# Sandwich layer on 8 cores: first scores of a quad issued in front of the transposed maxima, and the last quad's value products grouped in pairs

## The chip, the cores and the metric

One Trainium2 chip, 8 cores, one program on all of them. The time is device microseconds (us) of the slowest core. Engines: PE (TensorE) with its weight loads PEld, DVE (VectorE), ACT (ScalarE), POOL (GpSimd), SP (SyncE, which issues the DMAs).

## What is computed

A transformer layer of attention and a mixture of experts, each between two layer norms:

```python
x = x + layernorm(attn(layernorm(x)))      # x: 2 x 1024 x 128
x = x + layernorm(ffn(layernorm(x)))
# attn: 16 heads of 64, one shared key/value head, a null key in front, causal
#   sim = q k^T / 8 ; softmax over the keys ; out = p v ; out @ Wout
# ffn: softmax gate over 8 experts, the 2 best kept, swiglu experts, plus a shared swiglu
```

## The kernel before

Each core has 256 queries of one batch entry (every fourth) and all its 1024 keys. Heads are worked on four at a time, a **quad**: 4 heads x 256 queries = 1024 columns, quads 0 to 3. For each quad the scores are made transposed (keys on partitions, columns of queries in the free dimension), in **steps**: 6 in quad 0 (steps 0 to 5), 5 each in quads 1 and 2 (6 to 10, 11 to 15), 6 in quad 3 (16 to 21). In the text a step within its quad is "pos" 0, 1, ...

What PE issues for a step, in one hand-written order:

- `score(s)` (L813): the high parts of keys and queries (`high`, L838), then the low ones (`low`, L842), the causal mask (L866) and, at the last step, the edge key (L870 to L872). The rows of `q_hi` that hold the queries' maxima ride in the low products, so these must be ready before any `low`. At pos 0 all high products come first, then the wait for `rows_ready`, then the low ones. `score(s)` waits for the exponentials of step s-2 (two banks of scores).
- ACT makes the exponentials (L663 into `psums`, L670 into `probs`, three slots) and at pos 0 copies the finished heads (`take_heads`, L602).
- `weigh(s)` (L880): probabilities times values, 64-wide outputs in two column halves of the array (L894, L901). POOL (DVE for steps 18 to 20) adds the probabilities up in `psums` (`add_up`, L420), which for a quad can begin only when the product of its first tile has been issued.
- `make`: work for the next quad. `maximum_unit` (L795), 14 units for each quad, numbered 0 to 13 here: scores with queries on partitions, whose maxima DVE takes (L1194, L1198). When all 14 are done, DVE's `whole_maxima` (L1205) allows `turn_maxima` (L803, "mt"), a transposition on PE; DVE's `spread_rows` (L1219) then writes the two halves of the rows that `low` needs. `denominators` (L809, "den"): column sums of the previous quad, 64-wide, which DVE turns into reciprocals and multiplies into the heads (`normalize`, L1223). `queries` (L780, "q"): the queries of the quad after the next, made in quads 0 and 1, rounded by ACT (L580) and completed by DVE (`low_queries`, L1183).

All products of `make` share three banks of `misc` in the cyclic order of the list `uses`: the n-th use waits until DVE has read the one three before it (`take`, L758). DVE works through the same list in order, but for den, which it takes last in a quad (in quad 0 the q). In quad 1 it first makes two sums (L1320, L1322).

In the last quad `denominators_of_block(0)` ("den0") and `(1)` ("den1") each sum half of the columns; den1 waits for DVE's first transposition of den0 (`den_turned`, L1227, in `normalize_block(0)`), which DVE does only after its additions of steps 18 to 20. `project` (L942) is the output projection. After it come the norms, the gate and 24 pieces of the hidden layer with POOL's scaling (L546).

Of the kernel before, what the change touches and what calls it, by code (L numbers as in the profile page):

```python
# [61 lines left out]
def sandwich_layer(nc, x_own, x_keys, wq, wide_f, wide_b, wout, w_up, sw2, w2, select, out):  # L62
# [11 lines left out]
    QUADS = HEADS // QH  # L74
# [27 lines left out]
    steps, place, start = [], [], []  # L102
# [8 lines left out]
    S, NPB, QB = len(steps), 3, 3  # L111
    start.append(S)

    LQ = start[QUADS - 1]
    WEIGH_AT = [(0,), (), (1, 2), (), (3, 4)]
    BLOCK_STEPS = 2

    def total(parts):
# [33 lines left out]
    for g in range(KB):  # L152
        seen = P * (g + 1) + 2
        n = -(-seen // CH)
# [12 lines left out]

    WARM = (16, 3, 3, 8)
    WARM_LOADED, WARM_UNITS = (0, 4, 8), (4, 7, 8)
    FILL = {0: ["max"] * 4, 1: ["max"] * 4 + ["q"], 2: ["max"] * 5, 3: ["max", "den", "mt"], 4: []}  # L170

    def fill_of(q):
        if q == QUADS - 1:
            return {0: [("den", q - 1, 0)]}
        made, count = {}, 0
        for pos, kinds in (FILL if q else FIRST_FILL).items():
            made[pos] = []
            for kind in kinds:
                if kind == "den":
                    if q > 0:  # L180
                        made[pos].append(("den", q - 1, 0))
                elif kind == "q":
                    if q + 2 < QUADS:
                        made[pos].append(("q", q + 2, 0))
                else:
                    made[pos].append((kind, q + 1, count if kind == "max" else 1))
                    count += kind == "max"
        assert count == U
        return made
# [3 lines left out]
    uses = [("max", 0, i) for i in range(U)] + [("q", 1, 0), ("mt", 0, 1)]  # L193
# [2 lines left out]
        for pos, made in sorted(fill_of(q).items()):  # L196
            uses += made

    uses += [("o", QUADS - 1, 1), ("den", QUADS - 1, 0), ("proj", QUADS - 1, 0)]
    use_no = {u: n for n, u in enumerate(uses)}  # L200


# [8 lines left out]
    with ExitStack() as ctx:  # L211
# [545 lines left out]
        def _(pe):  # L757
# [52 lines left out]
                                   start=True, stop=True, skip_group_check=True)  # L810
                mm.then_inc(den_filled, 1)

            def score(s):  # L813
                q, parts = steps[s]
                par, pos = q % 2, place[s]
                if pos == 0:

                    pe.wait_ge(q_low, 2 * (q + 1))
                if q == 0 and pos in (0, BLOCK_STEPS):
                    pe.wait_ge(q_copied, 1 if pos == 0 else 2)  # L820
                if s >= 2:

                    pe.wait_ge(probs_ready, s - 1)
                    if edge_groups(s - 2):
                        pe.wait_ge(edge_ready, edges_after[s - 2])

                at, made = 0, []
                for kb, t0, t1 in parts:

                    end, col, masked = at + QH * (t1 - t0), QH * t0, t0 == GQ * kb  # L830
                    while at < end:
                        n = min(end, (at // CH + 1) * CH) - at

                        made.append((kb, step_cols(s)[:, at:at + n], slice(col, col + n), masked, at % CH == 0))
                        at, col, masked = at + n, col + n, False

                def high(kb, dst, cols, masked, first):
                    pe.matmul(dst, k_hi[:, kb * P:(kb + 1) * P], q_split[:, q % QB, cols], start=first, stop=False,  # L838
                              skip_group_check=True)

                def low(kb, dst, cols, masked, first):
                    return pe.matmul(dst, k_lo[:, kb * P:(kb + 1) * P], q_hi[:, par, cols], start=False, stop=True,  # L842
                                     skip_group_check=True)

                second = any(t1 > P for _, _, t1 in parts)
                if pos == 0 or s in (BLOCK_STEPS, LQ + BLOCK_STEPS):

                    for part in made:
                        high(*part)
                    if q == 0:  # L850
                        pe.wait_ge(kv_low, 1 if pos == 0 else 2)
                    else:
                        pe.wait_ge(q_moved[q - 1], 16)
                    for part in made:

                        pe.wait_ge(rows_ready, 2 * q + (2 if part[2].stop > COLS // 2 else 1))
                        mm = low(*part)
                else:
                    if pos == 1:
                        pe.wait_ge(rows_ready, 2 * q + (2 if second else 1))  # L860
                    for part in made:
                        high(*part)
                        mm = low(*part)
                for _, dst, _, masked, _ in made:
                    if masked:
                        mm = pe.matmul(dst[:, 0:P], identb, maskt, start=False, stop=True, skip_group_check=True)  # L866
                if edge_groups(s):
                    e0, e1 = (QH * g for g in edge_groups(s))
                    dst, last = step_cols(s)[0:KB, at:at + e1 - e0], slice(GQ * e0 + GQ - 1, GQ * e1, GQ)
                    pe.matmul(dst, k_hi[:, P:N + 1:P], q_split[:, q % QB, last], start=True, stop=False)  # L870
                    pe.matmul(dst, k_lo[:, P:N + 1:P], q_hi[:, par, last], start=False, stop=True)
                    mm = pe.matmul(dst, identb[0:KB, 0:KB], maske[0:KB, e0:e1], start=False, stop=True,  # L872
                                   skip_group_check=True)
                mm.then_inc(scores_ready, 1)
# [5 lines left out]
            def weigh(s):  # L880
                q, parts = steps[s]
                pe.wait_ge(probs_ready, s + 1)
                if place[s] == 0 and q:

                    pe.wait_ge(o_copied, q)
                bank = o_ps[:]
                if s >= LQ + BLOCK_STEPS:
                    bank = take(("o", q, 1)) if s == LQ + BLOCK_STEPS else O_LAST
                off = 0
                for kb, t0, t1 in parts:  # L890
                    w, dst = QH * (t1 - t0), slice(QH // 2 * t0, QH // 2 * t1)
                    src = probs[:, step_no[s] % NPB, off:off + w] if kb else psums[:, q % 2, QH * t0:QH * t1]
                    for odd in range(2):
                        mm = pe.matmul(bank[odd * DH:(odd + 1) * DH, dst], v_sb[:, kb, :], parity_of(src, odd),  # L894
                                       start=kb == 0 and (t0 == 0 or q == QUADS - 1), stop=False, skip_group_check=True)
                    off += w if kb else 0
                if edge_groups(s):
                    pe.wait_ge(edge_ready, edges_after[s])
                    g0, g1 = edge_groups(s)
                    for odd in range(2):  # L900
                        mm = pe.matmul(bank[odd * DH:(odd + 1) * DH, P // 2 * g0 + GQ - 1:P // 2 * g1:GQ], v_edge[:],  # L901
                                       edge_of(q, g0, g1, odd), start=False, stop=False, skip_group_check=True)
                mm.then_inc(av_done, 1)
# [113 lines left out]
            def make(q, pos, part):  # L1017
                for kind, of, i in fill_of(q).get(pos, [])[part]:
                    if kind == "q":
                        queries(of)  # L1020
                    elif kind == "max":
                        maximum_unit(of, i)
                    elif kind == "mt":
                        turn_maxima(of)
                    else:
                        denominators(of)

            for s, (q, _) in enumerate(steps):
                pos, last = place[s], s == start[q + 1] - 1
                if last:  # L1030

                    make(q, pos, slice(None))
                if s + 1 < S and s + 1 >= BLOCK_STEPS:
                    score(s + 1)
                if not last:
                    make(q, pos, slice(0, 2))
                for n in WEIGH_AT[pos] if 0 < q < QUADS - 1 else (pos,):
                    if BLOCK_STEPS <= start[q] + n < S - 1:
                        weigh(start[q] + n)
                if not last:  # L1040
                    make(q, pos, slice(2, None))
                if s == LQ + BLOCK_STEPS:
                    denominators_of_block(0).then_inc(den_filled, 1)

                    take(("proj", QUADS - 1, 0))
                    pe.wait_ge(wout_centered, 1)
                    pe.wait_ge(o_done, QUADS - 1)
                    project(0, range(PAIRS - 2))
# [463 lines left out]
```

## Time and profile before

| | |
|---|---|
| median of 3 runs | 125.98 us (125.81 to 125.98) |
| the profiled execution, its own time | 125.95 us |
| its span, slowest core | 124.2 us (cores: 122.7 to 124.2) |
| granted clock of the cores | 0.988 to 1.000 |
| PE busy, share of the span | 116.0 us, 93% |
| DVE | 90.8 us, 73% |
| POOL | 80.0 us, 64% |
| ACT | 77.4 us, 62% |

The span runs from the first to the last instruction of a core; 1.75 us of the execution's time lie outside it. Matmuls are pipelined, and the duration in a row includes the tail of a product; the distance from one start to the next tells what it costs PE.

### The profile page before, as it was taken

Reading aid. Unit: us, or ns where it says so; the run is one execution under the profiler, and the core shown is the slowest. Engines: PE = TensorE matmul, PEld = TensorE weight load, DVE = VectorE, ACT = ScalarE, POOL = GpSimd, SP = SyncE. Lnnn points to the kernel's source line nnn. Section 1 sums busy time; section 2 is a strip of 40 time slices with the busy share of each in tenths; the row PEclk is TensorE's granted clock in tenths of the full one; section 3 lists DMA queues with packets and bytes.
Section 4 is the critical chain, followed back from the end, with each engine's and each line's share of the span. In section 5 each row is a group of like instructions: output and inputs, shape, how many; then the busy total and the mean of one; then the engine's idle time right before and its main releaser. Section 6 shows DMA issues by size and latency. Waiting matters only on the chain.

```text
span 124.2 us, 2357 instructions; the slowest of 8 cores (122.7 to 124.2 us)
## 1 busy us (share of the span) xinstructions
PE 116.0 (93%) x795; PEld 83.2 (67%) x795; DVE 90.8 (73%) x251; ACT 77.4 (62%) x166; POOL 80.0 (64%) x82
## 2 busy tenths in 40 slices
PE   6998999999999999999999999999899999999960
PEld 2345667676846666276564566788499999988940
DVE  5586498887869668755757994685558498999923
ACT  4047895838498573059564633275857999965681
POOL 7012980698999999945899257087270899957700
PEclk9999999999999999999999999999999999999997
DMA  3899999147122250400000000000000000000001
GB/s 86 182 241 304 236 339 360 70 123 186 24 39 90 35 176 0 87 0 5 0 0 0 0 0 5 3 0 0 0 5 0 0 0 0 5 3 0 0 0 42
DMA packets 4463, 8.21 MB, mean 66 GB/s; under 512 B 412, under 2 KB 3676, under 8 KB 4324
## 3 DMA queue, kind: packets, MB, share of 16 engines
q1 hardware_dynamic: 4452, 8.07, 24.1%
q8 instruction: 6, 0.10, 0.4%
q14 instruction: 5, 0.04, 0.1%
HBM read 7.15 MB, written 0.13 MB: 59 GB/s over the span
## 4 chain that ended last, share of the span: by engine, by line
PE 70%; POOL 12%; issue 6%; DVE 5%; ACT 4%; POOLq 1%; DVEq 0%
PE o_ps L894 12%; POOL probs L546 12%; PE misc L795 10%; PE misc L951 8%; PE scores L842 8%; PE scores L838 7%; PE scores L1104 4%; PE misc L894 3%; PE misc L809 2%; PE misc L780 2%; PE scores L951 2%; DVE q_hi L1219 2%; PE misc L942 2%; PE scores L866 2%; PE misc L803 1%
## 5 line engine op out<-in xcount | busy, mean ns | idle before, releaser
L420 POOL TENSOR_TENSOR psums<-psums,probs 128x512 f32<-128x512 f32 (+6 forms) x27 | 30.0, 1110 | 9.2 <-issue 3.4
L670 ACT ACTIVATE probs<-scores 128x512 f32<-128x512 f32 (+3 forms) x20 | 15.3, 768 | 14.7 <-PE scores L866 7.3
L546 POOL TENSOR_TENSOR probs<-probs,comb_wide 128x256 f32<-128x256 f32 x22 | 18.5, 876 | 6.6 <-ACT comb_wide L741 4.5
L1194 DVE CUSTOM_DVE_ANT_0 misc<-misc,wideb_sb 128x258 f32<-128x258 f32 (+2 forms) x32 | 14.6, 471 | 8.0 <-PE misc L795 7.9
L481 POOL TENSOR_TENSOR wu_lo<-wu_raw,wu_hi 128x752 fp32r<-128x752 f32 x8 | 14.3, 1796 | 3.4 <-ACT wu_hi L585 3.4
L838 PE MATMUL scores<-q_split,keys_both 128*128 128x512 f32 (+3 forms) x48 | 15.9, 363 | 0.0
L1410 DVE TENSOR_TENSOR q_split<-probs,q_hi 128x256 fp32r<-128x256 f32 (+1 forms) x24 | 14.9, 644 | 1.2 <-ACT q_hi L729 1.2
L842 PE MATMUL scores<-q_hi,keys_both 128*128 128x512 f32 (+3 forms) x48 | 15.1, 353 | 0.7 <-DVE q_hi L1219 0.6
L1198 DVE TENSOR_REDUCE m_part<-misc 128x1 f32<-128x384 f32 (+2 forms) x24 | 12.9, 552 | 0.8 <-PE misc L795 0.7
L795 PE MATMUL misc<-keys_both,q_split 128*128 128x258 f32 (+5 forms) x42 | 11.6, 362 | 0.6 <-DVE m_part L1194 0.6
L894 PE MATMUL o_ps<-probs,v_sb 128*64 128x256 f32 (+6 forms) x108 | 12.0, 352 | 0.0
L729 ACT ACTIVATE q_hi<-probs 128x256 fp32r<-128x256 f32 (+1 forms) x24 | 9.6, 418 | 3.0 <-POOL probs L546 3.0
L842 PEld LDWEIGHTS scores<-q_hi,keys_both 128*128 128x128 f32 x48 | 8.9, 188 | 3.0 <-issue 1.6
L663 ACT ACTIVATE psums<-scores 128x512 f32<-128x512 f32 (+1 forms) x6 | 4.4, 742 | 10.3 <-PE scores L866 6.4
L951 PE MATMUL misc<-key_scale 128*128 128x512 bf16 x31 | 9.9, 491 | 1.0 <-POOL eps_sb L470 1.0
L1104 PE MATMUL scores<-xo_hi,wu_hi 128*128 128x256 f32 (+1 forms) x46 | 9.7, 291 | 0.8 <-DVE probs L1404 0.4
L1404 DVE TENSOR_TENSOR probs<-xk_sb,scores 128x256 f32<-128x256 f32 (+1 forms) x23 | 9.2, 411 | 1.4 <-ACT xk_sb L718 1.4
L838 PEld LDWEIGHTS scores<-q_split,keys_both 128*128 128x128 f32 x48 | 8.6, 188 | 2.0 <-issue 0.8
L894 PEld LDWEIGHTS o_ps<-probs,v_sb 128*64 128x64 f32 x108 | 6.5, 136 | 4.7 <-issue 2.9
L795 PEld LDWEIGHTS misc<-keys_both,q_split 128*128 128x128 f32 x42 | 6.6, 189 | 4.3 <-issue 2.4
L718 ACT ACTIVATE xk_sb<-scores 128x256 f32<-128x256 f32 (+1 forms) x23 | 8.6, 381 | 1.1 <-DVE probs L1404 0.8
L1104 PE MATMUL scores<-xo_hi,wu_lo 128*128 128x256 f32 (+1 forms) x46 | 9.1, 279 | 0.0
(195 smaller groups left out, 262.0 us busy)
## 6 DMA issues: line engine op xcount, KB each, us to landing
wu_raw<-w_up SPq DMA_DIRECT2D x8, 376.0 KB, 6.3
down_w<-w SPq DMA_DIRECT2D x1, 1408.0 KB, 13.2
q_hi<-q_split SPq DMA_DIRECT2D x3, 256.0 KB, 5.2
wout_sb<-wout SPq DMA_DIRECT2D x1, 512.0 KB, 8.9
heads_out<-select SPq DMA_DIRECT2D x1, 504.0 KB
psums<-wq SPq DMA_DIRECT2D x1, 384.0 KB, 6.6
xk_sb<-x_keys SPq DMA_DIRECT2D x2, 128.0 KB, 2.8
xk_sb<-x_keys SPq DMA_DIRECT2D x1, 256.0 KB, 4.9
```

What stands on the lines that cost most here:

```text
L420: eng.tensor_tensor(acc, acc, probs[:, step_no[s] % NPB, off:off + w], ALU.add).then_inc(summed, 1)
L481: pool.tensor_tensor(wu_lo[:, :, chunk(c)], wu_raw[:, c % NRAW, :, :], wu_hi[:, :, chunk(c)].bitcast(F32), ALU.subtract).then_inc(up_low, 1)
L546: pool.tensor_tensor(hidden[0:rows, i % NH, :], hidden[0:rows, i % NH, :], comb_wide[0:rows, gate, :], ALU.mult).then_inc(scaled, 1)
L670: done = act.activation(probs[:, step_no[s] % NPB, 0:total(parts) - first], step_cols(s)[:, first:total(parts)], ACT.Exp)
L795: mm = pe.matmul(bank[:, 0:n], queries_now[:, g * P:(g + 1) * P], k_hi[:, c0:c0 + n], start=True, stop=True)
L838: pe.matmul(dst, k_hi[:, kb * P:(kb + 1) * P], q_split[:, q % QB, cols], start=first, stop=False, skip_group_check=True)
L842: return pe.matmul(dst, k_lo[:, kb * P:(kb + 1) * P], q_hi[:, par, cols], start=False, stop=True, skip_group_check=True)
L894: mm = pe.matmul(bank[odd * DH:(odd + 1) * DH, dst], v_sb[:, kb, :], parity_of(src, odd), start=kb == 0 and (t0 == 0 or q == QUADS - 1), s ...
L951: pe.matmul(bank.rearrange("p (j n) -> p j n", j=CH // P), some, some.unsqueeze(1).broadcast_to([P, CH // P, P]), start=True, stop=True, s ...
L1104: mm = pe.matmul(up_bank(i)[0:rows, m, :], weights[:, m, c0:c0 + rows], tokens[:], start=m == 0 and weights is wu_hi and tokens is xo_hi, ...
L1194: dve.tensor_tensor_reduce(out=bank, in0=bank, in1=maskn[:, 3 * P + 2 - n:], scale=1.0, scalar=LOWEST, op0=ALU.add, op1=ALU.max, accum_out ...
L1410: dve.tensor_tensor(hidden_lo[0:rows, i % NHS, :], hidden[0:rows, i % NH, :], hidden_hi[0:rows, i % NHS, :].bitcast(F32), ALU.subtract).th ...
```

## The change

Five things: (1) in quads 1 and 2 the last step's `make` runs inside the next `score`, between its high and its low products; "mt" and "den" move there, in this order (before: den, mt, and then the whole next score). (2) In quad 0 the value product of the last step goes to the same place; its mt stays in front. (3) The units are dealt out anew: 5, 3, 5, 1 over pos 0 to 3 in place of 4, 4, 5, 1, and at pos 2 three of them, not two, come ahead of the value products. (4) In the last quad the value products are issued as {0, 1} after the score of step 2, {2}, and {3, 4} after the score of step 5, in place of one after each score; den of quad 2 moves from pos 0 to pos 1. (5) den0 moves from pos 2 to the end of pos 4, right ahead of den1, and its use of a bank goes behind that of the projection.

```diff
+    WEIGH_LAST = [(), (0, 1), (2,), (), (3, 4), ()]
-    FILL = {0: ["max"] * 4, 1: ["max"] * 4 + ["q"], 2: ["max"] * 5, 3: ["max", "den", "mt"], 4: []}
+    FILL = {0: ["max"] * 5, 1: ["max"] * 3 + ["q"], 2: ["max"] * 5, 3: ["max"], 4: ["mt", "den"]}
+    UNITS_AHEAD = 3
...
         if q == QUADS - 1:
-            return {0: [("den", q - 1, 0)]}
+            return {1: [("den", q - 1, 0)]}
...
-    uses += [("o", QUADS - 1, 1), ("den", QUADS - 1, 0), ("proj", QUADS - 1, 0)]
+    uses += [("o", QUADS - 1, 1), ("proj", QUADS - 1, 0), ("den", QUADS - 1, 0)]
...
-            def score(s):
+            def score(s, meanwhile=None):
...
                     for part in made:
                         high(*part)
+                    if meanwhile:
+                        meanwhile()
...
-                if last:
-
+                ahead = UNITS_AHEAD if 0 < q < QUADS - 1 and pos == 2 else 2
+
+                def weigh_steps():
+                    for n in (pos,) if q == 0 else (WEIGH_AT if q < QUADS - 1 else WEIGH_LAST)[pos]:
+                        if BLOCK_STEPS <= start[q] + n < S - 1:
+                            weigh(start[q] + n)
+
+                if last and q == 0:
                     make(q, pos, slice(None))
-                if s + 1 < S and s + 1 >= BLOCK_STEPS:
-                    score(s + 1)
-                if not last:
-                    make(q, pos, slice(0, 2))
-                for n in WEIGH_AT[pos] if 0 < q < QUADS - 1 else (pos,):
-                    if BLOCK_STEPS <= start[q] + n < S - 1:
-                        weigh(start[q] + n)
-                if not last:
-                    make(q, pos, slice(2, None))
+                    score(s + 1, weigh_steps)
+                elif last and q < QUADS - 1:
+                    score(s + 1, lambda: make(q, pos, slice(None)))
+                    weigh_steps()
+                elif not last:
+                    if s + 1 >= BLOCK_STEPS:
+                        score(s + 1)
+                    make(q, pos, slice(0, ahead))
+                    weigh_steps()
+                    make(q, pos, slice(ahead, None))
+                if s == S - 2:
+                    denominators_of_block(0).then_inc(den_filled, 1)
                 if s == LQ + BLOCK_STEPS:
-                    denominators_of_block(0).then_inc(den_filled, 1)
-
                     take(("proj", QUADS - 1, 0))
```

## Rows read from the trace of the kernel before

**Rows 1.** Busy time of the engines in the last quad (windows)

```profile
70.40:84.00 13.60, 13.60 (x121) 9.63 (x121) 9.93 (x19) 5.67 (x12) 6.90 (x6) 1.00 0.01 2
```

**Rows 2.** Timeline of PE, handover from quad 0 to 1: start, duration, instruction

```profile
34.83 0.39 PE L803 MATMUL misc<-wide_sb,m_all 128*8 128x128 f32 x2
...
36.08 1.01 PE L842 MATMUL scores<-q_hi,keys_both 128*128 128x512 f32 x2 [0.20 <-DVE q_hi L1219]
...
37.09 0.66 PE L894 MATMUL o_ps<-probs,v_sb 128*64 128x192 f32 x8
...
37.90 0.50 PE L838 MATMUL scores<-q_split,keys_both 128*128 128x512 f32 x1
```

**Rows 3.** Timeline of DVE, 35 to 51 us

```profile
35.25 1.29 DVE L1219 TENSOR_TENSOR q_hi<-misc,wide_sb 8x512 fp32r<-8x512 f32 x2 [1.13 <-PE misc L803]
...
39.27 0.42 DVE L1322 TENSOR_REDUCE x_sum<-x_sb 128x2 f32<-128x256 f32 x1
39.73 0.30 DVE L1194 CUSTOM_DVE_ANT_0 misc<-misc,wideb_sb 128x130 f32<-128x130 f32 x1
...
39.94 0.47 DVE L1194 CUSTOM_DVE_ANT_0 misc<-misc,wideb_sb 128x258 f32<-128x258 f32 x1
...
44.95 1.41 DVE L1183 TENSOR_TENSOR q_split<-misc,q_split 64x512 fp32r<-64x512 f32 x2 [0.89 <-ACT q_split L580]
...
49.63 0.42 DVE L1194 CUSTOM_DVE_ANT_0 misc<-misc,wideb_sb 128x258 f32<-128x258 f32 x1
...
50.15 0.18 DVE L1205 TENSOR_REDUCE m_all<-m_part 128x8 f32<-128x24 f32 x1
```

**Rows 4.** Timeline of PE, quad 1

```profile
40.91 0.39 PE L838 MATMUL scores<-q_split,keys_both 128*128 128x512 f32 x1
...
43.30 0.98 PE L780 MATMUL misc<-early 128*128 128x256 f32 x6
...
45.85 1.95 PE L894 MATMUL o_ps<-probs,v_sb 128*64 128x448 f32 x16
```

**Rows 5.** Timeline of PE, handover from quad 1 to 2

```profile
49.15 0.38 PE L795 MATMUL misc<-keys_both,q_split 128*128 128x258 f32 x1
49.47 1.08 PE L809 MATMUL misc<-psums,key_scale 128*64 128x512 f32 x4
50.48 0.39 PE L803 MATMUL misc<-wide_sb,m_all 128*8 128x128 f32 x2
...
51.73 1.01 PE L842 MATMUL scores<-q_hi,keys_both 128*128 128x512 f32 x2 [0.21 <-DVE q_hi L1219]
...
52.75 1.51 PE L894 MATMUL o_ps<-probs,v_sb 128*64 128x320 f32 x12
```

**Rows 6.** Timeline of PE, quad 2, units 4 to 7

```profile
58.47 0.66 PE L795 MATMUL misc<-keys_both,q_split 128*128 128x258 f32 x3
59.42 0.45 PE L795 MATMUL misc<-keys_both,q_split 128*128 128x384 f32 x1 [0.29 <-DVE m_part L1194]
59.70 0.39 PE L838 MATMUL scores<-q_split,keys_both 128*128 128x512 f32 x1
```

**Rows 7.** Timeline of PE, handover from quad 2 to 3

```profile
64.71 0.38 PE L795 MATMUL misc<-keys_both,q_split 128*128 128x258 f32 x1
...
68.10 1.51 PE L894 MATMUL o_ps<-probs,v_sb 128*64 128x320 f32 x12
```

**Rows 8.** Timeline of PE, last quad, start of the score of step 19

```profile
73.99 0.50 PE L838 MATMUL scores<-q_split,keys_both 128*128 128x512 f32 x1
74.33 0.39 PE L842 MATMUL scores<-q_hi,keys_both 128*128 128x512 f32 x1
74.56 0.39 PE L838 MATMUL scores<-q_split,keys_both 128*128 128x512 f32 x1
```

**Rows 9.** Timeline of DVE, last quad, first transposition of the denominators

```profile
81.16 0.44 DVE L1227 STREAM_TRANSPOSE den_t<-misc 128x256 f32<-128x256 f32 x1
```

**Rows 10.** Timeline of POOL, last quad, additions of step 16

```profile
72.50 1.54 POOL L420 TENSOR_TENSOR psums<-psums,probs 128x384 f32<-128x384 f32 x2 [3.43 <-issue]
```

## The prediction

> **What bounds the kernel now.** I read the table of busy times first, then the stretches, then the timelines of PE and DVE side by side around each place that the diff touches, and the chain of waits last. PE is busy 93% of the span and the chain that ended last runs through it up to the up-projections, so up to about 90 us whatever takes PE's time sets the end. In the last quad PE is busy 13.60 of 13.60 us while DVE, ACT and POOL have a third or more free [rows 1]: there is no wait to win there, only cost of issue. The waits of PE stand in two kinds of places. One is the handover between quads: PE turns the maxima, issues the next high products, and then stands before the low ones until DVE has spread the rows [rows 2, 5, 7]. The other is the run of four units in quads 1 and 2, where the bank rotation makes unit 7 wait for DVE [rows 6]. Behind 84 us everything (norms, gate, hidden pieces with POOL's scaling) hangs on the projection, so a shift at the projection should reach the end whole.
>
> I follow one number through the quads: how much earlier PE is than before, at matching points. Durations are starts to starts.
>
> **Handover 0 to 1.** Before: mt at 34.83, low products from 36.08 to 37.09, value product of step 5 to 37.90, then score 7 [rows 2]. After: high products end about 35.6 (0.31 of mt, two times 0.23), the value product's 0.81 follows, then two low products of 0.23 and the mask. DVE's spreading, 1.29 from 35.25, ends at 36.54 [rows 3], just when the first low product starts; the second needs it and comes later. Score 7 starts at about 37.0: 0.85 earlier. ACT had step 5's exponentials long before, so the value product brings no new wait.
>
> **Quad 1.** Nothing of the 0.85 survives, I think. DVE makes its two sums until 39.7 whatever PE does, and takes unit 0 at 39.73 and unit 1 from 39.94 to 40.47 [rows 3]. Unit 4 is now in front of score 8 and takes unit 1's bank, so it cannot start before 40.5; score 8 starts about 40.65 instead of 40.91 [rows 4]. The score takes 1.03 (2048 columns at 0.23 per 512, and the masks), unit 5 follows, DVE has it done at about 42.55, and q, which takes unit 5's bank, starts at 42.6 where it started at 43.30 [rows 4]: 0.7 earlier. Then comes a new wait. Unit 10 uses q's bank, and is now in front of the value products (three units ahead). That bank is free when DVE has completed the queries: before, q's start at 43.30 and DVE's end at 44.95 + 1.41 = 46.36 [rows 3], 3.1 later with the semaphore. So unit 10 can start at 42.6 + 3.1 = 45.7. PE needs for q, score 9 and units 8 and 9 the 2.55 between 43.30 and 45.85 [rows 4], less 0.15 for the change of width to the value products, and is there at 45.0. PE stands 0.7 us. Unit 10 and the change of weights' width take 0.35, the value products start at 46.05, against 45.85 [rows 4], and as unit 10 (0.18) no longer follows them, the quad ends where it ended. Gain so far: 0. Bounds: -0.3 if ACT is late with the queries, +0.7 if this bank wait is covered.
>
> **Handover 1 to 2.** Before: unit 13 at 49.15, den 49.47, mt 50.48, low 51.73, end 52.75, 3.60 in all [rows 5]. After, counted from unit 13's start A: its product lasts 0.38, then DVE needs 0.52 for the maximum and 0.18 for m_all (49.63 to 50.33) [rows 3] and a hand-over of 0.05: mt at A+1.15. PE has unit 13 (0.12) and the high products (0.47) in front of it and stands 0.5. This is the price of moving den away, which had covered DVE's work. Then mt 0.31, den with the change of width 1.2, first low product at A+2.75. DVE starts 0.42 behind mt (34.83 to 35.25) [rows 2, 3] and spreads for 1.29, so that the second low product starts at A+2.9 to 3.0; it and the mask give 3.4 to 3.5. I take 0.1 gained; bounds -0.2 (den's change of width both ways counted in full) and +0.35 (none).
>
> **Quad 2.** Before, units 4 to 7 took from 58.47 to 59.70, 1.23, with a wait recorded before unit 7 [rows 6]; their 1284 columns at 0.23 per 512 are 0.58. After, unit 4 comes behind unit 3 in front of score 13 and its bank is free (no sums on DVE in this quad, which idles before unit 2). Units 5 to 7 then wait for nothing: DVE has 1.03 of score to catch up. There is no q here, so unit 10's bank is unit 7's and long free. Gain 0.6; bounds 0 and 0.7.
>
> **Handover 2 to 3.** Before 3.39 from unit 13 at 64.71 to the value products at 68.10 [rows 7], less than the other since all first scores need only the first half of the rows. After: A+1.15 for mt, 0.31, den 1.2, low 0.53, masks 0.28: 3.47. I take -0.1; bounds -0.2 and +0.1. Gain at 68 us: 0.6.
>
> **Last quad.** Grouping leaves out two of six changes between 128-wide and 64-wide products. What one costs: the first high product after value products takes 0.34 to the next start, the following one 0.23 [rows 8], so leaving costs 0.11; entering, unit 13 with 258 columns (0.12 by length) took 0.32 before den's first product [rows 5], 0.1 to 0.2. That makes 0.22 a group, 0.45 for two (bounds 0.2 and 0.6). The Trainium skill ("TensorE: Matmul & The Clock Gate", Part 2, step 1) says that PE pulls the next weight load ahead of running matmuls, so that loading is hidden; by it a change of group would cost nothing and this term would be 0. Rows 8 and 5 speak against that here, so I keep 0.45.
>
> Against it stands a new wait. den0 now comes right before den1, and den1 may start only when DVE has transposed den0. Before, the transposition ran at 81.16 for 0.44 [rows 9] beside value products. Now PE has nothing between them: the tail of den0's last product and the hand-over (0.1), 0.44, and a hand-over back (0.05) are 0.6 (bounds 0.5 and 0.75).
>
> The other moves cost nothing, with this cover. den of quad 2 comes 1 us of score later, so DVE has its heads ready about 74.4; the projection asks at 75.3. If that cover went it would cost the difference. The value product of step 16 moves behind score 18, and POOL, which may not add before it, started at 72.50 and needed 1.54 [rows 10]; now it starts near 72.9 and is done at 74.5, when the scores of step 19, whose exponentials need that slot, are just ready. So at most 0.1 of ACT's time, which has 3 us of slack. DVE's additions of step 18 start at 75.7 rather than 76.31, and those of step 20 end near 79.8, before den0 at 81. ACT's exponentials of 19 and 20 are done before PE asks for them in the pair.
>
> **Sum.** 0 + 0.1 + 0.6 - 0.1 + 0.45 - 0.6 = 0.45 us earlier at the projection. Against the profiled execution's 125.95 (span 124.2 and 1.75 around it), itself within 0.03 of the median, that gives 125.5 us, 0.35% faster. No change to DMAs: the queries' move to `q_hi` waits for the score of the previous quad's end only and is issued long before.
>
> **Rivals.**
> 1. *Grouping is free of cost before, so nothing is won by it* (the rule above, and in rows 1 PE shows no idle time): 0.45 falls away, gain 0, 125.95. For it: weight loads overlap elsewhere. Against it: 0.34 against 0.23.
> 2. *The waits are softer than I think*: unit 10's wait is covered or the 0.85 of the first handover otherwise kept. Gain 0.45 + 0.7 = 1.15, 124.8. Against it: DVE's 3.1 us from q to its end are a chain through ACT and DVE that PE cannot shorten.
> 3. *Slower: turned maxima wait for a late DVE.* With den gone from in front of mt only the high products, 0.5, cover DVE. If DVE is still on units 11 and 12 when unit 13 is written, each handover grows by a unit's reduction, about 0.45. Two make 0.9: gain 0.45 - 0.9, or 126.4. It decides from 0.35 a handover on. Against it: DVE now gets unit 10 before the value products and has only two units left behind them, which it should finish just as unit 13 ends.
> 4. *No wait at den0*: had PE been late there anyway, 0.6 more: 124.9. The order in the code makes this unlikely.
>
> **How the numbers follow.** Forecast (gain 0.25 to 0.8) 0.42; rival 1 0.20; rivals 2 and 4 together 0.20; rival 3 0.14, leaving 0.04 for other losses. A measurement of this kernel tells 0.2%, 0.25 us, from no change. Faster: the forecast's 0.42 and 0.20, 0.62; same: rival 1 and its neighbourhood, 0.21; slower: 0.17. The range runs from 124.9, near rivals 2 and 4, to 126.1, which holds rival 1 and half of the lesser losses but not rival 3; what lies outside is about 0.1 on either side. The forecast's own range is 125.15 to 125.7.
>
> **What would show it.** In the changed profile: PE's wait for `rows_ready` gone at the first handover; score 7 near 37.0; a wait of 0.5 to 0.7 at the third unit ahead of the value products in quad 1 only, released by DVE L1183; waits of 0.5 at both later mt, released by m_all; no wait in quad 2's units; and 0.6 before den1, released by DVE L1227. Without the wait at unit 10, rival 2 holds; if mt starts more than 1.5 behind unit 13, rival 3; if the last quad without its wait is not shorter, rival 1.

## The result: 5% slower

Median 132.62 us (132.19 to 133.22, 4 runs) against 125.93 us before on the same chip; ratio 1.0535, 95% interval 1.0504 to 1.0566. The prediction was 125.5 us, with a range of 124.9 to 126.1.

The profiled execution took 133.22 us with a span of 131.4. The first rows to read in it are two of the page, the granted clock in 40 slices and DVE's additions (busy, then the mean of one in ns):

```profile
PEclk9999999999999999999999999755799999999999
...
L422 DVE TENSOR_TENSOR psums<-psums,probs 128x512 f32<-128x512 f32 (+1 forms) x5 | 8.7, 1737 | 1.7 <-POOL psums L422 1.3
```

Five additions that read two tensors of 512 columns or less take 1737 ns each, and TensorE's clock falls near 84 us, which it did nowhere before. The busy times by stretch, for the last quad and what follows (as in [rows 1]: length, then busy us and instructions of PE, PEld, DVE, ACT and POOL, then the granted clock, the DMA share and GB/s):

```profile
70.40:84.00 13.60, 10.79 (x91) 7.34 (x89) 11.02 (x11) 5.32 (x11) 9.32 (x6) 0.98 0.01 2
84.00:96.00 12.00, 10.31 (x60) 8.24 (x61) 5.80 (x18) 3.03 (x14) 0.17 (x1) 0.60 0.00 0
```

PE, busy 13.60 of 13.60 us before, is now busy 10.79. Its timeline from the last quad's first value products on:

```profile
67.71 1.51 PE L898 MATMUL o_ps<-probs,v_sb 128*64 128x320 f32 x12
...
78.81 1.73 PE L898 MATMUL misc<-probs,v_sb 128*64 128x256 f32 x16
80.37 0.60 PE L927 MATMUL misc<-psums,key_scale 128*64 128x256 f32 x4
80.91 0.28 PE L912 MATMUL misc<-probs_edge,key_scale 8*64 8x8 f32 x4
85.69 1.12 PE L927 MATMUL misc<-psums,key_scale 128*64 128x256 f32 x4 [4.50 <-DVE den_t L1238]
...
97.23 0.51 PE L1115 MATMUL scores<-xo_hi,wu_hi 128*128 128x256 f32 x2 [0.38 <-DVE xo_hi L1387]
```

den0 is over at 81.1, 0.7 ahead of the kernel before, which started den1 at 81.84. Then den1 waits 4.5 us for the transposition of den0. From den1 to the first up-projection it takes another 11.54 us, where before it took 8.21 (81.84 to 90.05), with the clock at 1.2 GHz in most of it. So the 7.2 us of span are 3.85 at den1 and 3.33 behind it.

Who holds DVE stands in the chain of work that ended last (start, us, what), and in POOL's timeline beside it:

```profile
76.16 2.18 DVE psums L422
...
78.46 0.70 DVE psums L422
...
79.18 2.80 DVE psums L422
...
82.11 2.62 DVE psums L422
...
84.75 0.42 DVE psums L422
85.18 0.37 DVE den_t L1238
```

```profile
73.24 1.89 POOL L422 TENSOR_TENSOR psums<-psums,probs 128x384 f32<-128x384 f32 x2 [3.99 <-ACT probs L672]
75.30 0.73 POOL L422 TENSOR_TENSOR psums<-psums,probs 128x256 f32<-128x256 f32 x1 [0.17 <-POOL psums L422]
75.98 1.79 POOL L483 TENSOR_TENSOR wu_lo<-wu_raw,wu_hi 128x752 fp32r<-128x752 f32 x1
78.96 2.46 POOL L534 TENSOR_TENSOR early<-down_w,early 128x1024 fp32r<-128x1024 f32 x1 [1.19 <-PE scores L876]
81.38 2.79 POOL L534 TENSOR_TENSOR keys_both<-down_w,early 128x1024 fp32r<-128x1024 f32 x1
```

An addition of 512 columns takes 0.70 when POOL is idle. The one issued at 76.16 ends half a us behind the POOL instruction of 75.98; that of 79.18 half a us behind the one of 78.96; that of 82.11 again half a us behind the one of 81.38, which had itself waited. Two of POOL's instructions are the low parts of the down weights, which POOL may begin once the last scores are made. The change brought the end of those scores forward by 2.3 us, from 81.1 to 78.8, and so POOL into the middle of DVE's additions. Two moves did most of it: the value product of step 19 (1.01 from its start to the next, 79.14 to 80.15) and den0 (0.75, 76.03 to 76.78) went from in front of the last scores to behind them. Another 0.4 PE was ahead already at 68 us. PE in the kernel before:

```profile
76.03 0.60 PE L923 MATMUL misc<-psums,key_scale 128*64 128x256 f32 x4
...
76.78 1.60 PE L942 MATMUL misc<-wout_sb,heads_out 128*128 128x128 f32 x12
...
79.14 1.08 PE L894 MATMUL misc<-probs,v_sb 128*64 128x256 f32 x8
80.15 0.45 PE L838 MATMUL scores<-q_split,keys_both 128*128 128x384 f32 x1
```

In the kernel before POOL's low parts began at 81.29, when the last addition (80.81 for 0.43) was just over, 0.05 us clear of it:

```profile
75.16 1.78 POOL L481 TENSOR_TENSOR wu_lo<-wu_raw,wu_hi 128x752 fp32r<-128x752 f32 x1
81.29 2.38 POOL L532 TENSOR_TENSOR early<-down_w,early 128x1024 fp32r<-128x1024 f32 x1 [4.35 <-PE scores L872]
```

### The profile page after: what moved, and what is told of

Same layout as the page of the kernel before. It is cut to its first block, busy times and chain, and to the rows that moved or that the text cites. A ratio compares the mean times of both kernels' runs of the same rounds, so it can differ in the third digit from the quotient of the medians.

```text
span 131.4 us, 2357 instructions; the slowest of 8 cores (129.8 to 131.4 us)
## 1 busy us (share of the span) xinstructions
PE 118.4 (90%) x795; PEld 85.9 (65%) x795; DVE 96.3 (73%) x251; ACT 77.6 (59%) x166; POOL 80.5 (61%) x82
## 2 busy tenths in 40 slices
DMA packets 4463, 8.21 MB, mean 62 GB/s; under 512 B 412, under 2 KB 3676, under 8 KB 4324
## 4 chain that ended last, share of the span: by engine, by line
PE 55%; POOL 13%; DVE 12%; issue 8%; DMA 4%; ACT 4%; POOLq 1%; SPq 1%; DVEq 0%
POOL probs L548 11%; PE o_ps L898 10%; PE misc L797 9%; DVE psums L422 7%; PE scores L844 6%; PE scores L840 5%; DMA xk_sb<-x_keys 4%; PE scores L1115 3%; PE scores L946 3%; PE scores L955 2%; PE misc L782 2%; POOL psums L422 2%; PE misc L811 2%; PE misc L805 1%; PE scores L870 1%
## 5 line engine op out<-in xcount | busy, mean ns | idle before, releaser
L534 POOL TENSOR_TENSOR keys_both<-down_w,early 128x1024 fp32r<-128x1024 f32 (+2 forms) x3 | 5.3, 1777 | 12.4 <-DVE xn L1367 12.4
L955 PE MATMUL misc<-key_scale 128*128 128x512 bf16 x31 | 9.1, 456 | 1.0 <-POOL eps_sb L472 1.0
L422 DVE TENSOR_TENSOR psums<-psums,probs 128x512 f32<-128x512 f32 (+1 forms) x5 | 8.7, 1737 | 1.7 <-POOL psums L422 1.3
```

The lines of the kernel that those rows point to most:

```text
L422: eng.tensor_tensor(acc, acc, probs[:, step_no[s] % NPB, off:off + w], ALU.add).then_inc(summed, 1)
```

## The experiments

Theory A: DVE's additions stand still while a POOL instruction that began ahead of them runs. Theory B: the order on PE, with den0 and the value products late, makes the wait. All ratios are to the kernel before on the same chip.

### Hold POOL's parts of the down weights

```diff
             pool.wait_ge(scores_ready, S)
+            pool.wait_ge(summed, sums_after[S - 1])
             for n, (i0, i1) in enumerate(DOWN_CUT):
```

> The changed kernel, but POOL starts its low parts of the down weights only when DVE's last addition is done. Theory A (DVE's additions, which read two tensors of SBUF, stand still while POOL works): the additions take 0.7 us each again once the low part of the last up chunk is through, den0 is followed by a wait of about 0.6 us and not 4.5, PE stays at full clock behind it, and the time is 125.0 to 125.4 us. Theory B (den0 and the value products stand too late in PE's order, whoever slows DVE): the wait before den1 stays above 3 us and the time above 130 us.

Measured: 126.03 us, ratio 1.002 (0.9998 to 1.0041). Theory B is out as the cause of the long wait: PE's order is that of the change, and nearly all of the loss is gone. But the time is above the 125.0 to 125.4 expected. PE and DVE:

```profile
81.82 0.65 PE L928 MATMUL misc<-psums,key_scale 128*64 128x256 f32 x4 [0.64 <-DVE den_t L1239]
```

```profile
76.15 5.01 DVE L422 TENSOR_TENSOR psums<-psums,probs 128x512 f32<-128x512 f32 x5 [1.34 <-POOL psums L422]
81.23 0.45 DVE L1239 STREAM_TRANSPOSE den_t<-misc 128x256 f32<-128x256 f32 x1
```

The additions end at 81.16: the one of step 18 still stood behind the low part of the last up chunk (POOL, from 75.98 for 1.79).

### Keep PE busy in the wait

```diff
                 if s == S - 2:
                     denominators_of_block(0).then_inc(den_filled, 1)
+                    keep_warm(16, scores[:, 0, 1, :])
```

> The changed kernel with 16 further matmuls of 512 columns (3.5 us, not read by anyone) between den0 and den1, so that PE isn't idle in the wait. If the half clock behind the wait is a consequence of PE's idle time: den1 starts at the same time as before (85.7 us), the granted clock stays 1.00 in 84 to 96 us, and the time falls by the 3.3 us that this stretch took longer than in the kernel before, to about 129.3 us. If the stretch is slow for another reason: 132.6 us, unchanged.

Measured: 129.83 us, ratio 1.0317 (1.0302 to 1.0333). That is 0.5 above what was expected. The wait ends at the same time, and the granted clock of the stretch behind it (84 to 96 us) is 1.00:

```profile
81.03 3.63 PE L955 MATMUL scores<-key_scale 128*128 128x512 bf16 x16
85.58 0.65 PE L927 MATMUL misc<-psums,key_scale 128*64 128x256 f32 x4 [0.93 <-DVE den_t L1239]
...
93.84 0.50 PE L1116 MATMUL scores<-xo_hi,wu_hi 128*128 128x256 f32 x2 [0.38 <-DVE xo_hi L1388]
```

From den1 to the up-projection it is 8.26 us again. So of the 6.7 us lost, 2.8 (132.62 to 129.83; 3.3 by the two profiles) are the clock at 1.2 GHz that followed PE's idle stretch, and the rest is the wait itself.

### Each half alone

The handovers with the old last quad:

```diff
-    WEIGH_LAST = [(), (0, 1), (2,), (), (3, 4), ()]
+    WEIGH_LAST = [(0,), (1,), (2,), (3,), (4,), ()]
...
-            return {1: [("den", q - 1, 0)]}
+            return {0: [("den", q - 1, 0)]}
...
-                if s == S - 2:
-                    denominators_of_block(0).then_inc(den_filled, 1)
                 if s == LQ + BLOCK_STEPS:
+                    denominators_of_block(0).then_inc(den_filled, 1)
```

(and the order of the banks as before.)

> The handovers and the units dealt out anew, with the last quad as in the kernel before (a value product after each score, den of quad 2 at pos 0, den0 at pos 2, its bank as before). Theory A: the loss is all in the last quad; here the 0.4 us that the changed kernel is ahead at the last quad's first value products come through to the end, 125.5 us. If the handovers carried part of the loss (a wait that only shows later): 126 us or more.

Measured: 125.52 us, ratio 0.9969 (0.9953 to 0.9986). The kernel before with only the last quad of the change, that is the opposite edits:

> The other half alone: the kernel before with the last quad of the change (pairs, den of quad 2 at pos 1, den0 ahead of den1). Theory A: POOL is released by the last scores ahead of DVE's additions here too, so nearly the whole loss is here, 132 to 133.5 us. If the loss needs both halves: under 129 us.

Measured: 133.26 us, ratio 1.0583 (1.0549 to 1.0616). The halves come to -0.4 and +7.4 us, 7.0 together, against the 6.7 of the whole change. The handovers are a small gain, the whole loss is the last quad's.

### Provoke it in the kernel before

```diff
-            pool.wait_ge(scores_ready, S)
+            pool.wait_ge(scores_ready, S - 1)
             for n, (i0, i1) in enumerate(DOWN_CUT):
+                if n == 1:
+                    pool.wait_ge(scores_ready, S)
```

> The kernel before, PE's order untouched; only POOL's first low part of the down weights (it writes to a tensor that scores don't read) may start with the scores of step 20 instead of those of step 21, some 2 us earlier. Theory A (blocked additions): it starts at about 79.2, DVE's first addition of step 20, due at 80.09, ends near 82.2 instead of 80.8, POOL's second part stands in front of the other addition, which ends near 85.0, den1 starts near 85.5 instead of 81.84, PE goes to half clock, and the time is 131 to 133 us. Theory B (PE's order is what makes it slow): nothing happens, 126.0 us.

Measured: 132.0 us, ratio 1.0474 (1.0442 to 1.0505). No instruction of PE, DVE or ACT was moved; one of POOL's starts earlier. DVE's additions of step 20 and POOL's two parts (this core began about 1 us earlier than the one above):

```profile
79.13 2.15 DVE L420 TENSOR_TENSOR psums<-psums,probs 128x512 f32<-128x512 f32 x1 [1.06 <-ACT probs L672]
...
81.31 2.44 DVE L420 TENSOR_TENSOR psums<-psums,probs 128x256 f32<-128x256 f32 x1
```

```profile
78.33 2.40 POOL L534 TENSOR_TENSOR early<-down_w,early 128x1024 fp32r<-128x1024 f32 x1 [2.35 <-PE scores L868]
80.67 2.80 POOL L534 TENSOR_TENSOR keys_both<-down_w,early 128x1024 fp32r<-128x1024 f32 x1
```

The two additions take 2.15 and 2.44 us in place of 0.69 and 0.43. They take turns: the addition that was issued at 79.13 goes when POOL's first is done, POOL's second (issued at 80.67) stretches to 2.80 as it waits for that, and the next addition, issued at 81.31, waits for POOL's second. den1 then waited 3.2 us and the clock fell. This is the mechanism by itself. The Trainium skill states it ("SBUF — State Buffer", "Who interferes with whom"): a DVE instruction with two SBUF inputs contends with a GpSimd instruction that reads SBUF, the port that they share is an exclusive lock, and the order of issue decides who is blocked. These rows agree, down to the turns.

POOL doesn't slow every DVE instruction. In the kernel before, POOL's instruction of 81.29 ran until 83.67, and DVE beside it went at full pace with instructions that read one tensor of SBUF (`o_ps` lies in PSUM); the same transposition took 0.45 with POOL idle (85.81 in the changed kernel), and an addition of 256 columns 0.43:

```profile
81.87 0.45 DVE L1232 STREAM_TRANSPOSE inv<-inv 128x256 f32<-128x256 f32 x1
82.35 0.42 DVE L1243 TENSOR_TENSOR heads_out<-o_ps,inv 128x256 f32<-128x256 f32 x1
```

### Undo parts of the last quad

```diff
-    WEIGH_LAST = [(), (0, 1), (2,), (), (3, 4), ()]
+    WEIGH_LAST = [(), (0, 1), (2,), (3,), (4,), ()]
```

> The changed kernel with only the pair of steps 19 and 20 (of the quad's steps 4 with 5) taken apart: step 19's product goes in front of the scores of step 21, which release POOL. Theory A: POOL's low parts start 1.1 us later, near 80.0; the additions of step 19 get through unblocked (end 79.9), those of step 20 don't or half: between 127 and 131 us, and better than 132.6. If den0's place next to den1 is the cause: 132 us or more, as nothing of it is changed.

Measured: 129.92 us, ratio 1.0311 (1.0281 to 1.0341). den0 back at pos 2 with all else of the change, its bank too:

```diff
-                if s == S - 2:
-                    denominators_of_block(0).then_inc(den_filled, 1)
                 if s == LQ + BLOCK_STEPS:
+                    denominators_of_block(0).then_inc(den_filled, 1)
```

> The changed kernel with den0 (and its use of a bank) back at its old place, 4 us ahead of den1. Theory A: DVE can't transpose den0 before its own blocked additions are done, so den1 starts at about 85.7 as in the changed kernel, 132 to 133 us. If den0 right before den1 makes the long wait: the wait goes, 125 to 126 us.

Measured: 130.38 us, ratio 1.0354 (1.0328 to 1.038). Here my number missed, though the long wait is there as theory A has it. The reason is in the timelines: den0 now stands ahead of the last scores, so these and POOL come later too. In both runs the additions of step 19 get through and the second of step 20 is caught (2.51 and 2.53), where the change has two caught besides that of step 18. den1 waits 2.3 and 2.1. Counted from DVE's addition of step 18 (76.16 in the change, 75.53 and 75.51 in these runs), POOL's first low part starts 2.80 behind in the change, 3.95 with the pair undone and 4.08 with den0 back: each of the two moves had brought it forward by over 1 us. The lines of the second:

```profile
79.55 0.69 DVE L422 TENSOR_TENSOR psums<-psums,probs 128x512 f32<-128x512 f32 x1 [0.34 <-ACT probs L672]
...
80.27 2.53 DVE L422 TENSOR_TENSOR psums<-psums,probs 128x256 f32<-128x256 f32 x1
```

```profile
79.59 2.93 POOL L534 TENSOR_TENSOR early<-down_w,early 128x1024 fp32r<-128x1024 f32 x1 [2.48 <-PE scores L876]
```

The addition of 79.55 had begun 0.04 ahead of POOL and ran at full pace; POOL stretched.

### Hold all of POOL's work behind its additions

```diff
             for s in range(LQ, LQ + BLOCK_STEPS):
                 add_up(pool, s)
+            pool.wait_ge(summed, sums_after[S - 1])
             low_experts(NCHUNK - 1)
```

> The changed kernel with all of POOL's work behind its additions held until DVE's last addition: the low part of the last up chunk too. In the run that held only the down weights' parts the addition of step 18 still took 2.2 us beside that chunk. Theory A: now 0.7 each, the last addition ends near 80.2 when the exponentials allow it, and den0 (80.4 to 81.0) sets den1: a wait of 0.6 and den1 at 81.7, 125.8 to 126.0 us. If something else slows the addition of step 18: it stays at 2.2 and the time at 126.0.

Measured: 125.92 us, ratio 0.9996 (0.9982 to 1.0011). DVE, and PE's den1:

```profile
78.87 1.15 DVE L422 TENSOR_TENSOR psums<-psums,probs 128x512 f32<-128x512 f32 x2 [0.52 <-ACT probs L673]
81.18 0.45 DVE L1239 STREAM_TRANSPOSE den_t<-misc 128x256 f32<-128x256 f32 x1 [1.17 <-PE misc L913]
```

```profile
81.78 0.65 PE L928 MATMUL misc<-psums,key_scale 128*64 128x256 f32 x4 [0.65 <-DVE den_t L1239]
```

All additions of 512 columns are at 0.7, they are over at 80.0, and what is left is the wait of 0.65 for the transposition. That wait eats what the grouping and the handovers gained.

### Versions that beat both kernels

With that, den0 goes between the two value products:

```diff
                     for n in (pos,) if q == 0 else (WEIGH_AT if q < QUADS - 1 else WEIGH_LAST)[pos]:
+                        if start[q] + n == S - 2:
+                            denominators_of_block(0).then_inc(den_filled, 1)
...
-                if s == S - 2:
-                    denominators_of_block(0).then_inc(den_filled, 1)
```

> The changed kernel with all of POOL's work behind its additions held until DVE's last addition, and den0 issued between the value products of steps 19 and 20 instead of behind both. DVE has its additions done at 80.0 and can transpose den0 (filled by 80.3) beside the product of step 20. The wait of 0.65 before den1 goes and den1 starts near 81.2 instead of 81.78: 125.3 us. If the value products had simply moved the work and nothing hides the transposition: 125.9 us.

Measured: 125.55 us, ratio 0.9964 (0.9949 to 0.9978). The wait before den1 is gone, as expected, but the time is 0.25 above the 125.3 expected. The transposition (80.36 for 0.45) runs beside the product of step 20, and den1 starts at 80.96. Then the wait at unit 10 in quad 1:

```diff
-                ahead = UNITS_AHEAD if 0 < q < QUADS - 1 and pos == 2 else 2
+                ahead = UNITS_AHEAD if 1 < q < QUADS - 1 and pos == 2 else 2
```

> As e10_held_den_between, and in quad 1 only two units ahead of the value products again (quad 2 keeps three), so that unit 10, whose bank the queries hold, comes behind them. In the changed kernel PE stood 0.5 us there by its profile, 0.8 in starts. If that wait is real time and not covered by another: another 0.3 to 0.6 us less than e10_held_den_between, near 124.9 us. If DVE sets the pace of quad 1 anyway: no difference to it.

Measured: 124.6 us, ratio 0.9891 (0.9872 to 0.9911). And the same line on the handovers alone:

> The handovers alone (last quad as in the kernel before, POOL not held), which gave 125.52 us, with two units ahead in quad 1. Same question as in e12_and_two_ahead without the last quad's part: 125.1 us if the wait at unit 10 is real time, 125.5 if not.

Measured: 124.8 us, ratio 0.9914 (0.9893 to 0.9934). The one line is worth 0.7 to 0.9 us, more than expected. PE in quad 1, first with three units ahead (e10_held_den_between):

```profile
37.08 0.48 PE L841 MATMUL scores<-q_split,keys_both 128*128 128x512 f32 x1
...
42.70 0.98 PE L783 MATMUL misc<-early 128*128 128x256 f32 x6 [0.36 <-DVE m_part L1210]
...
45.81 0.44 PE L798 MATMUL misc<-keys_both,q_split 128*128 128x386 f32 x1 [0.50 <-DVE q_split L1195]
46.18 1.95 PE L899 MATMUL o_ps<-probs,v_sb 128*64 128x448 f32 x16
...
49.30 0.39 PE L798 MATMUL misc<-keys_both,q_split 128*128 128x258 f32 x1
```

and with two (e13_handovers_two_ahead):

```profile
37.28 0.48 PE L840 MATMUL scores<-q_split,keys_both 128*128 128x512 f32 x1
...
45.41 1.95 PE L898 MATMUL o_ps<-probs,v_sb 128*64 128x448 f32 x16
...
48.72 0.38 PE L797 MATMUL misc<-keys_both,q_split 128*128 128x258 f32 x1
```

From score 7 to the value products it is 9.10 against 8.13 us. Part of that is unit 10 itself, which comes behind them in the second; up to unit 13 it is 12.22 against 11.44, 0.78 less.

## Why the prediction was wrong

The step that failed is the one costed at nothing: "DVE's additions of step 18 start at 75.7 rather than 76.31, and those of step 20 end near 79.8, before den0 at 81". They start at 76.16 and end at 85.2, and den1 starts 4.5 us behind den0, not 0.6. I had followed what each moved product delays, but for POOL only up to its additions; that the last scores also release POOL's low parts of the down weights, and that these then run beside DVE, I did not follow. None of the four rivals held it either; the one for slower put the lateness of DVE at the handovers. A sign was in the trace of before: the five additions of DVE have 512 columns or 256, and one of them, beside POOL's instruction of 75.16, took 1.18 us where the others of 512 took 0.69.

```profile
76.31 1.18 DVE L420 TENSOR_TENSOR psums<-psums,probs 128x512 f32<-128x512 f32 x1 [1.71 <-ACT probs L670]
...
80.09 0.69 DVE L420 TENSOR_TENSOR psums<-psums,probs 128x512 f32<-128x512 f32 x1 [1.05 <-ACT probs L670]
```

I had read the first as one row of three instructions merged, 2.73 us, in which it doesn't show. What a wait of 4.5 us does to the clock was not in the sum either, since the longest wait foreseen was 0.7.

Two readings behind that step were wrong too. "DVE, ACT and POOL have a third or more free" holds for ACT and POOL; DVE, the engine that mattered, was busy 9.93 of 13.60 us [rows 1], 27% free. And POOL's additions were to be done at 74.5: they started at 73.24 (forecast 72.9) and took 1.89 us, not 1.54, and with the one of step 17 they ended at 76.03. That is why DVE's first addition came at 76.16 and not at 75.7. ACT's exponentials of step 19, from 75.24, waited some 0.5 us for POOL, not 0.1. Neither delay reached PE: with POOL held the additions are over at 80.0, ahead of den0's end.

The other steps, by the changed profile against [rows 2] to [rows 7]:

- **Handover 0 to 1**: score 7 at 37.29 where 37.0 was forecast and 37.90 was before; 0.6 gained of 0.85. The mechanism holds: no recorded wait for the rows there.
- **Quad 1**: the wait at unit 10 is there (0.50), released by DVE's completion of the queries, and 3.11 behind q's start as worked out (42.91 to 46.02). q itself came 0.3 later than forecast, behind a wait of 0.36 for DVE's maximum of unit 5, so the quad ended 0.36 later than before (unit 13 at 49.51, not 49.15), against 0 forecast, just past the bound of -0.3.
- **Handover 1 to 2**: 3.45 instead of 3.60, 0.15 gained, 0.1 forecast. mt begins 1.18 behind unit 13, 1.15 forecast, but the wait in front of it is recorded as 0.34, not 0.5. (The forecast's A+2.75 for the first low product doesn't follow from its terms: 1.15, 0.31 and 1.2 are 2.66; the 3.4 to 3.5 rests on DVE's rows and is unaffected.)
- **Quad 2**: unit 13 at 64.36 against 64.71, so 0.56 gained in the quad, 0.6 forecast; the wait before unit 7 is gone.
- **Handover 2 to 3**: 3.35 against 3.39; I forecast a loss of 0.1. At the last quad's first value products PE is 0.39 ahead, 0.6 forecast.
- **Grouping**: from there to the end of den0 13.42 us (80.91, and 0.22 for four such products, as from 76.56 to 76.78 before), before to den1 13.74: 0.32, with 0.45 forecast. So the same products took less time with fewer changes of width, and by its own sign rival 1 does not hold.
- **The wait for den0's transposition**: hidden under the long wait in the changed kernel, and 0.65 by itself with POOL held, 0.6 forecast.

With only the blocked additions taken away (e9_both_held) the time is 125.92, the same as before (ratio 0.9982 to 1.0011). So the sum of what I had counted was off as well: by the rows above it is 0.06 and not 0.45 (-0.36 up to the end of quad 1, then 0.15, 0.56, 0.04, 0.32, and 0.65 lost before den1). Most of the 0.4 is quad 1, where nothing was forecast and 0.36 was lost; the rest is mainly the grouping. That the time equals rival 1's is chance, as its reason does not hold. Of the other rivals, 2 and 4 fall with the waits at unit 10 and before den1, which are there, and 3 with mt at 1.18 behind unit 13.

## What to carry to other kernels

When an instruction is moved, list every semaphore that it raises and every engine that is let go by it, not only the work behind it in its own queue; an engine that comes free early can hurt one on the path. Before calling an engine's work hidden, look whether DVE instructions with two inputs in SBUF run at the same time as POOL's, and compare equal instructions one by one in the trace, unmerged. A bank in a rotation carries the chain of whoever had it last: pulling one unit ahead of a long product cost 0.7 to 0.9 us here.

## What the runs showed of the hardware

A wait of 4.5 us on PE was followed by 1.2 GHz (granted 0.60 over 84 to 96 us, and 0.50 from 84 to 93), though PE was busy again from 85.69; with matmuls in the same wait it stayed at 1.00; waits of 2.1 to 2.3 us in two other runs brought the granted clock of the stretch to 0.72, and in the runs where the longest wait in the last quad was 0.65 it stayed at 1.00. A blocked DVE instruction shows in its row as a long one, not as idle time: its engine looks busy (11.02 us in the last quad against 9.93) while it waits. And the blocking goes both ways: the DVE addition that began 0.04 ahead of POOL's took 0.69, and POOL's then took 2.93 (79.59), where the same instruction took 2.38 in the kernel before (81.29).
